# Loading the rounded high parts of four weights by casting DMAs from POOL's queue, in an attention and expert kernel on eight cores

**Profile.** The page is one execution under the profiler, slowest core; times in us unless marked ns, Lnnn a source line. Parts: engine busy times, 40 slices in busy tenths (PEclk is TensorE's granted clock), DMA queues, the critical chain, the costliest instruction groups (busy, mean ns, idle before and its releaser), DMA issues.

```text
span 167.8 us, 2362 instructions; the slowest of 8 cores (164.2 to 167.8 us)
## 1 busy us (share of the span) xinstructions
PE 157.8 (94%) x752; PEld 116.2 (69%) x752; DVE 115.7 (69%) x271; ACT 108.2 (64%) x213; POOL 71.2 (42%) x85
## 2 busy tenths in 40 slices
PE   7768799999999999999998899999999999999992
PEld 2257365777666766678766678888978788888872
DVE  1678997588789798999999994544885742532123
ACT  3215767699798999999684979837035527961131
POOL 1474988276785598657172456005360000000000
PEclk9978955899999999999999999999999999999999
DMA  4897170000000016000000000000000010000003
GB/s 116 232 282 153 12 240 4 0 0 4 0 0 0 0 45 210 0 0 4 0 0 0 0 0 0 6 0 0 2 0 4 0 62 32 4 0 31 0 0 125
DMA packets 6510, 6.58 MB, mean 39 GB/s; under 512 B 481, under 2 KB 6242, under 8 KB 6498
## 3 DMA queue, kind: packets, MB, share of 16 engines
q1 hardware_dynamic: 6498, 6.43, 13.7%
HBM read 5.38 MB, written 1.05 MB: 38 GB/s over the span
## 4 chain that ended last, share of the span: by engine, by line
PE 72%; ACT 8%; DVE 6%; DMA 5%; POOL 4%; issue 3%; SPq 2%; DVEq 0%; POOLq 0%
PE work_ps L518 28%; PE pT_ps L637 7%; PE score_ps L693 7%; PE pT_ps L693 7%; PE score_ps L627 6%; DMA w_raw<-in_w_qkv 5%; PE score_ps L626 4%; PE work_ps L710 3%; PE o_ps L652 3%; PE o_ps L651 3%; ACT qk L761 2%; ACT pT_hi L761 2%; ACT probs L794 2%; PE work_ps L722 1%; POOL x_rows L1153 1%
## 5 line engine op out<-in xcount | busy, mean ns | idle before, releaser
L1169 POOL TENSOR_TENSOR probs<-probs,inv_total 128x512 f32<-128x512 f32 x26 | 27.1, 1046 | 18.3 <-DVE inv_total L1014 18.3
L919 DVE TENSOR_TENSOR pT_lo<-pT_ps,pT_hi 128x512 fp32r<-128x512 f32 x32 | 21.9, 684 | 4.6 <-ACT pT_hi L761 4.5
L1007 DVE CUSTOM_DVE_ANT_0 probs<-score_ps,mask 128x512 f32<-128x512 f32 x32 | 21.7, 681 | 3.2 <-PE score_ps L627 2.8
L794 ACT ACTIVATE probs<-probs,shift 128x512 f32<-128x512 f32 x32 | 22.9, 715 | 0.9 <-DVE shift L1007 0.8
L637 PE MATMUL pT_ps<-ident,probs 128*128 128x128 f32 x128 | 20.6, 284 | 1.7 <-DVE pT_lo L919 1.7
L761 ACT ACTIVATE pT_hi<-pT_ps 128x512 fp32r<-128x512 f32 x32 | 18.9, 592 | 4.9 <-PE pT_ps L637 4.6
L919 DVE TENSOR_TENSOR wqkv_split<-hid,qk 128x512 fp32r<-128x512 f32 x16 | 12.2, 765 | 14.3 <-ACT qk L761 14.3
L637 PEld LDWEIGHTS pT_ps<-ident,probs 128*128 128x128 f32 x128 | 13.7, 140 | 8.9 <-issue 6.8
L627 PE MATMUL score_ps<-wqkv_split,qk 64*128 64x512 f32 x32 | 16.8, 524 | 0.0
L761 ACT ACTIVATE qk<-work_ps 64x512 fp32r<-64x512 f32 x24 | 14.2, 592 | 3.9 <-PE work_ps L518 3.4
L853 ACT ACTIVATE hid<-work_ps,cols 128x512 f32<-128x512 f32 x16 | 10.9, 683 | 8.2 <-PE work_ps L518 7.9
(11 more groups left out here) (118 smaller groups left out, 365.0 us busy)
## 6 DMA issues: line engine op xcount, KB each, us to landing
w_raw<-in_w_fc SPq DMA_DIRECT2D x2, 1024.0 KB, 5.6
x_rows<-in_x SPq DMA_DIRECT2D x4, 256.0 KB, 5.8
w_raw<-in_w_qkv SPq DMA_DIRECT2D x3, 256.0 KB, 7.4
hid<-in_w_sq SPq DMA_DIRECT2D x1, 768.0 KB, 8.1
adj_words<-in_adj SPq DMA_DIRECT2D x2, 256.0 KB, 6.3
out<-mask SPq DMA_DIRECT2D x4, 128.0 KB, 1.7
out<-n_rows SPq DMA_DIRECT2D x4, 128.0 KB, 1.8
bo_rows<-in_b_o SPq DMA_DIRECT2D x1, 128.0 KB, 7.5
```

The costliest lines, as they stand in the source:

```text
L794: A(probs[:, i, :], probs[:, i, :], ACT.Exp, bias=shift[:, i:i + 1], scale=-1.0, accum_out=total[:, i:i + 1]).then_inc(exp_done, 1)
L919: V.tensor_tensor(dst, src, f32(hi), ALU.subtract).then_inc(done, 1)
L1007: V.tensor_tensor_reduce(out=probs[:, i, :], in0=score_ps[g % 2][:], in1=mask[:, b, t, :], scale=-SCALE, scalar=3.0e38, op0=ALU.add, op1=A ...
L1169: G.tensor_tensor(probs[:, i, :], probs[:, i, :], inv_total[:, i:i + 1].broadcast_to([P, TOKENS]), ALU.mult).then_inc(probs_done["pool"], 1)
```

**Starting point.**

| what | before |
|---|---|
| time, median of 3 runs | 168.56 us (167.08 to 169.15) |
| the profiled execution, span of the slowest core | 167.8 us (all cores 164.2 to 167.8) |
| PE busy | 157.8 us, 94% |
| DVE busy | 115.7 us, 69% |
| ACT busy | 108.2 us, 64% |
| POOL busy | 71.2 us, 42% |
| DMA, all on SP's queue | 6.58 MB, mean 39 GB/s |

**Task.**

```python
x = x + attention(layernorm(x), adj)      # 4 heads of 64, masked softmax, then @ Wo + bo
n = layernorm(x) * ln_g + ln_b
a = n @ attn_w.T + attn_b + layernorm_input_of_this_block      # x_attn
h = gelu(a @ fc1_w[e].T + fc1_b[e])       # expert e: 256 -> 1024
y = h @ fc2_w[e].T + fc2_b[e]             # 1024 -> 256
x = x + gelu(y @ next_w.T + next_b)
```

**Patch.** Five DMAs in POOL's instruction stream read `w_fc1`, `w_sq[W_O]`, `w_sq[W_NEXT]` and the two halves of `w_fc2` straight from HBM into the fp32r tiles of the high parts; source and destination differ in type. They stand in slots 0 to 3. The eight rounding copies on POOL and the two on ACT are gone. The raw weights are still loaded by SP, and the low parts are still subtracted on POOL, which now waits for the raw and the cast load.

```diff
 ACT_STEPS:
-    (5, 3): [('wsq', 0, 0)],
-    (8, 0): [('wsq', 0, 2)],
 POOL_STEPS:
-    (0, 1): [('masks', 1, 0), ('xbo', 1, 0)],
-    (2, 0): [('fc1', 0, 0)],
+    (0, 1): [('hi_in', 0, 0), ('hi_in', 0, 1), ('masks', 1, 0), ('xbo', 1, 0)],
+    (1, 0): [('hi_in', 0, 2)],
+    (2, 0): [('hi_in', 0, 4), ('fc1', 0, 0)],
+    (3, 0): [('hi_in', 0, 3)],
...
-            def square_weights_high(b, w):
-                act.wait_ge(wsq_in, 16)
-                copy(wsq_hi[:, w], w_raw_sq[:, w], wsq_hi_done)
...
             def square_weights_low(b, w):
                 done = wo_lo_done if w == W_O else wnext_lo_done
-                pool.wait_ge(wsq_hi_done, 1 if w == W_O else 2)
+                pool.wait_ge(wsq_in, 16)
+                pool.wait_ge(wo_hi_in if w == W_O else wnext_hi_in, 16)
                 low_part(wsq_lo[:, w], w_raw_sq[:, w], wsq_hi[:, w], done)
 
-            def fc1_high(i):
+            def load_high_parts(b, i):
+                sq_d = w_sq.rearrange("w (c p) n -> p w c n", p=P)
+                if i == 0:
+                    pool.dma_start(fc1_hi[:], w_fc1.rearrange("(c p) h -> p c h", p=P)).then_inc(fc1_hi_in, 16)
+                elif i == 1:
+                    pool.dma_start(wsq_hi[:, W_O], sq_d[:, W_O]).then_inc(wo_hi_in, 16)
+                elif i == 2:
+                    pool.dma_start(wsq_hi[:, W_NEXT], sq_d[:, W_NEXT]).then_inc(wnext_hi_in, 16)
+                else:
+                    half = slice((i - 3) * HC // 2, (i - 2) * HC // 2)
+                    pool.dma_start(fc2_hi[:, half],
+                                   w_fc2.rearrange("(c p) d -> p c d", p=P)[:, half]).then_inc(fc2_hi_in, 16)
+
+            def fc1_split(b, i):
                 if i == 0:
                     pool.wait_ge(fc1_in, 16)
-                part = slice(i * HID // W_PARTS, (i + 1) * HID // W_PARTS)
-                G.tensor_copy(fc1_hi[:, :, part], w_raw_fc1[:, :, part]).then_inc(fc1_hi_done, 1)
...
-            def fc1_low(i):
-                pool.wait_ge(fc1_hi_done, i + 1)
+                    pool.wait_ge(fc1_hi_in, 16)
                 part = slice(i * HID // W_PARTS, (i + 1) * HID // W_PARTS)
                 low_part(fc1_lo[:, :, part], w_raw_fc1[:, :, part], fc1_hi[:, :, part], fc1_lo_done)
 
-            def fc2_high(i):
+            def fc2_split(b, i):
                 if i == 0:
                     pool.wait_ge(fc2_in, 16)
-                part = slice(i * HC // W_PARTS, (i + 1) * HC // W_PARTS)
-                G.tensor_copy(fc2_hi[:, part], w_raw_fc2[:, part]).then_inc(fc2_hi_done, 1)
-
-            def fc2_low(i):
-                pool.wait_ge(fc2_hi_done, i + 1)
+                    pool.wait_ge(fc2_hi_in, 32)
                 part = slice(i * HC // W_PARTS, (i + 1) * HC // W_PARTS)
                 low_part(fc2_lo[:, part], w_raw_fc2[:, part], fc2_hi[:, part], fc2_lo_done)
```

More of the change, by code:

```diff
@@ L367, in build @@
         wqkv_in = [sem(f"wqkv_in{i}") for i in range(3)]
+        fc1_hi_in, fc2_hi_in = sem("fc1_hi_in"), sem("fc2_hi_in")
+        wo_hi_in, wnext_hi_in = sem("wo_hi_in"), sem("wnext_hi_in")
         wsq_in, cols_in = sem("wsq_in"), sem("cols_in")
@@ L387, in build @@
         next_ready = sem("next_ready")
-        wqkv_hi_done, wsq_hi_done = sem("wqkv_hi_done"), sem("wsq_hi_done")
+        wqkv_hi_done = sem("wqkv_hi_done")
         wattn_hi_done, ones_split = sem("wattn_hi_done"), sem("ones_split")
-        fc1_hi_done, fc2_hi_done = sem("fc1_hi_done"), sem("fc2_hi_done")
         bnext_zeroed, bnext_hi_done = sem("bnext_zeroed"), sem("bnext_hi_done")
@@ L892, in _ @@
                      "yT": yT_take, "n": n_hi, "a": a_hi, "hidden": hidden, "y2": y2_hi, "z": z_gelu,
-                     "wsq": square_weights_high, "wattn": attn_weights_high, "bnext": next_bias_high}
+                     "wattn": attn_weights_high, "bnext": next_bias_high}
             def fill(s, place):
@@ L1217, in _ @@
             steps = {"roots1": x_roots, "roots2": x1_roots, "xbo": add_b_o, "masks": make_masks, "o": o_lo,
-                     "wsq": square_weights_low, "fc1": fc1_split, "fc2": fc2_split}
+                     "wsq": square_weights_low, "hi_in": load_high_parts, "fc1": fc1_split, "fc2": fc2_split}
             def fill(s, place):
```

**Effect.** Slower: a run takes 5.4% more time than it did.

| what | before | after |
|---|---|---|
| time, median of 6 runs | 168.5 us (167.08 to 169.15) | 178.6 us (176.09 to 179.12) |
| ratio after to before | | 1.054, 95% interval [1.043, 1.065] |
| profiled execution, span of the slowest core | 167.8 us | 174.4 us (all cores 169.5 to 174.4) |

The kernel became 5.4% slower. The medians are those of all six runs, while the ratio compares only the runs that were not in the chip's slower state, of which there were two after the change. The profiled execution after the change is the fastest of the six (176.09 us), so its trace shows less of the loss than the other runs had. Its slowest core is core 5, while before it was core 0; where that matters, the same core is compared.

A forecast was written before the change was run, and what follows sets the result against it. The prediction took PE to bound the kernel where the change acts, with no idle time from 20 to 56 us. It summed 168.56 - 0.2 (ACT's copies gone) + 0.5 (POOL's delay reaching PE) = 168.9 us, range 166.6 to 172.2.

The forecast's parts named there:

- The step that failed: Slots 0 to 3: five issues on POOL just use up the room before PE stands; about 0.5 us reaches PE.
- What is removed is mostly beside the path: POOL loses 5.5 us of casts in eight places, ACT 1.3 us at 34 and 38 us, where PE has work queued.
- ACT's 0.2 us of gain: The end comes 0.2 us earlier for ACT's two removed copies, since ACT has the least slack of the helpers there.
- The price of an issue: Each casting load issued from POOL's queue costs 1 to 1.5 us, five cost 5 to 7.5 us over four slots.
- POOL can fall behind by 6.0 us before PE stands: Between the first division, ending at 25.51 us, and PE's transposes at 31.48 us, POOL has 6.0 us of room.
- a changed clock: PE's half clock from 20 to 28 us, 0.55, could last longer or end earlier, widening the range a microsecond each side.
- The way to the other side: POOL stands some 10 us at fc1's first low part, divisions 4 us late, PE stops: about 172.5 us, chance 0.20.

**Why the prediction was wrong.**

The prediction said 168.9 us (166.6 to 172.2) and no measurable change; the kernel took 178.6 us, a ratio of 1.054 [1.043, 1.065].

**The main cause.** POOL's queue had room for too few descriptors. The two loads of fc2 could be issued only when earlier loads had landed, and POOL, which works in order, stood idle 2.97 and 2.32 us ahead of them (core 5) with the softmax divisions behind it. PE then waited 2.3 to 5.6 us for the third tile's division, on every core, and ran below full clock for some time behind that. With the room (`dynamic_dma_scratch_size`) doubled from 1024 to 2048 bytes and nothing else changed, the kernel took 168.93 us, 1.003 [0.999, 1.007] of the time before. With the small room kept and the two fc2 loads moved from slots 2 and 3 to slots 8 and 10 it took 168.44 us. With the small room kept and fc1's first low part moved away instead, so that POOL no longer waited for fc1's landing there, it took 176.98 us, so that wait was not the cause.

**The step that failed.** The prediction set five issues of 5 to 7.5 us against 6.0 us in which POOL may fall behind, and let 0.5 us reach PE. It put POOL's standing ahead of an issue at nothing, and it was 5.3 us; the 6.0 us were 3.6 us on the core that became the slowest; and it let the clock behind PE's wait cost nothing in the sum. PE waited 3.5 us on that core, 4.0 us on the mean of the eight.

**"What is removed is mostly beside the path": nothing speaks against it.** The eight casts on POOL and the two copies on ACT were 5.5 and 1.3 us. In the kernel with the doubled room they are gone too, and its time stays within the error of that before. What the removal is worth by itself was not measured, and ACT's 0.2 us of gain are too few to be seen.

**The price of an issue: too high as a term, and the wrong kind of term.** The prediction put five issues at 1 to 1.5 us each, 5 to 7.5 us. They took 0.73 to 0.96 us, 4.0 us in all. What it left out is the standing ahead of an issue, 5.3 us, which depends on what is still under way in the queue. With it, and less the cast that is gone and the gaps that POOL had before, the third tile's division started 7.4 us later. That this lies in the forecast 5 to 7.5 us is luck. The Trainium skill, "Perfetto Trace Analysis", section "DMA Instruction — SWDGE (GPSIMD)", says that such an instruction ends in the profile when its descriptors are written, not when the data has moved. The trace agrees: fc1's issue shows 0.96 us and its landing 9.9 us.

**"POOL can fall behind by 6.0 us before PE stands": too much.** It was read on core 0, the slowest core before, where PE was at half clock just then (0.55 from 20 to 28 us) and so came late to its transposes. It was also read from the first tile, while the loads of fc2 stand ahead of the third tile's division; on core 0 that tile had as much, 6.3 us, so it is the core that misled. Before the change, on core 5, the third tile's division and PE's transposes of it were at

```profile
27.85 1.03 POOL L1169 TENSOR_TENSOR probs<-probs,inv_total 128x512 f32<-128x512 f32 x1
...
32.48 0.66 PE L637 MATMUL pT_ps<-ident,probs 128*128 128x128 f32 x4
```

so the room there was 32.48 - 28.88 = 3.6 us. After the change the same core's third division started at 35.22 us, 7.4 us later; 7.4 - 3.6 = 3.8 us, and PE waited 3.5 us.

**The clock nearly doubled the price of the wait.** The prediction let a changed clock only widen its range by a microsecond. Each core compared with itself in the two profiled executions, the spans grew by 3.7 to 9.5 us, by 7.4 us on the mean. Mean granted clock times span is an estimate of what a span would be at full clock. It grew by 3.9 us on the mean of the cores, from 161.4 to 165.3 us, and PE had waited 4.0 us. The other 3.5 us are then lower clock. From slowest core to slowest core it is the same split: 0.959 x 167.8 = 160.9 us and 0.941 x 174.4 = 164.1 us, so of the 6.6 us between them 3.2 us are waiting and 3.4 us clock. The split takes all time at the lower clock as lengthened in proportion. In the run with only fc1's low part moved, the core whose PE waited 0.5 us kept full clock from 36 to 44 us and ended at 167.9 us; one whose PE waited 5.6 us had 0.57 there and ended at 173.1 us. That the wait brings the clock down was not tested by itself. The Trainium skill, "TensorE: Matmul & The Clock Gate", Part 1, states that an idle TensorE is set back to 1.2 GHz, and these traces agree with it: 0.50 of 2.4 GHz on core 5 from 36 to 44 us, behind an idle stretch of 3.5 us.

**The way to the other side was named, at too low a price.** The prediction described a POOL that stands at fc1's first low part, divisions 4 us late and PE stopped, with 172.5 us and a chance of 0.20. The chain behind the standing was right. The place and the cause were not: POOL stood ahead of the issues and not at the low part, the divisions came 7 us late, and the clock's share was missing.

**What to carry to other kernels.**

A DMA issued from a computing engine's own stream can cost that engine more than its issue, here 5.3 us beside 4.0 us: ask what else is in that queue, how many descriptors each load needs and how many the queue has room for, and put large loads of many short rows where the earlier ones have landed. An idle time ahead of an issue that the profile puts down to "issue" and to no semaphore was the sign of it here; doubling the room, or moving the loads, each showed it in one run. Read the slack of an engine from the very item that stands behind the new work, and on several cores, since here a core at half clock showed 6.0 us of slack where another had 3.6 us.

**What was not expected of the hardware.**

- Two loads of 512 rows each were never under way together with 1024 bytes of room: the second went out 4.5 to 4.7 us after the first on the slowest core of each of the three kernels with that room, and 4.2 to 5.2 us after it on all their cores, whatever stood between them. With 2048 bytes and nothing between them both went out within 1.55 us, on all eight cores.
- Casting to fp32r by DMA cost the kernel nothing that could be measured once it had room, 1.003 [0.999, 1.007], although 2.62 MB more were read and the DMA engines were fully busy (share 1.02 on the slowest core) from 20 to 28 us. It also gained nothing that could be measured.
- The number of rows hardly shows in the issue: 0.73 us for the 256 rows of Wo, 0.81 us for the 512 rows of half of fc2. The longest was the 0.96 us for fc1's 256 rows, the first load of the queue.
